# A two-layer attention and state-space kernel: the first batch's inner prelude moved into the second batch's attention heads, with a longer lead of its units, a top-two-of-four chosen by pairs, and row gathers issued two by two

## The chip, the cores and the metric

The kernel runs on one core of a Trainium2 chip as a single launch. The metric is device time in microseconds (us) of that core, the median of repeated runs. The engines are TensorE (PE in the profile; its weight loads are PEld), VectorE (DVE), ScalarE (ACT), GpSimd (POOL) and SyncE (SP, which here only issues DMAs). Each engine executes its own list of instructions in order and meets the others through semaphores.

## The reference, cut to what matters

The input is two batches of 512 tokens with 256 features. The first layer adds an attention that keeps 32 keys a token and a mixture of experts; the second, "inner" layer adds a selective state space and a gated MLP whose hidden values are made sparse two of four.

```python
x = L0_attn_x                                    # 2 x 512 x 256
xn = _layernorm(x)
x = x + attn(xn) + experts(xn)                   # 16 heads, top-32 mask; top 2 of 8 experts
xn = _layernorm(x)
x = x + ssm(xn) + mlp(xn)
...
def ssm(x):                                      # _L1_attn_ref
    xp = jnp.einsum('bld,de->ble', x, W_x)       # 256 -> 64 + 16 + 16
    dt_low, B_proj, C_proj = xp[..., :64], xp[..., 64:80], xp[..., 80:]
    dt = softplus(jnp.einsum('blr,rd->bld', dt_low, W_dt) + b_dt)
    A = -jnp.exp(A_log)                          # 256 x 16
    def step(h, inp):
        dt_t, Bp_t, C_t, x_t = inp
        h = jnp.exp(dt_t[..., None] * A) * h + (dt_t * x_t)[..., None] * Bp_t[:, None, :]
        return (h, jnp.einsum('bdn,bn->bd', h, C_t))
    ...                                          # over the 512 tokens
    return y + x * D_skip

def mlp(x):                                      # _L1_ffn_ref, I = 1024
    h = silu(x @ w_gate) * (x @ w_up)
    g = h.reshape(B, S, I // 4, 4)
    _, idx = jax.lax.top_k(jnp.abs(g), 2)        # the earlier one wins a tie
    ...                                          # only the two chosen of each four stay
    return h_sparse @ w_down
```

## The kernel before

The work goes through five stages on the profile's clock: norm and projections (0 to 40 us), sixteen index heads that make the top-32 mask (40 to 142), 23 blocks of expert rows (142 to 285), 32 attention heads, sixteen for each batch (286 to 558.5), and the inner layer (558.5 to 769). Floating-point products of 32 bits are made of three matmuls (`matmul3`, lines 57 to 59): each operand is split in a high and a low part, and the low part is a subtraction on DVE or POOL.

**The attention heads.** `heads(eng, step)` calls `step(h, u, before, now, after)` on each of PE, ACT and DVE. A step works on head h's second half and on the first half of h + 1 and the output of h − 1; `project` on PE makes the queries of head h + 2 into PSUM bank 0. Steady steps are in `Fori` loops, for batch 0 and batch 1 alike; the ends of a batch stand outside. POOL splits the query and output weights, one pair of heads an iteration (`split(i)`, made of `split_q` and `split_o`), and in its first iterations also splits pieces of the MLP's weights (`fw_h`, `fw_l`) and fetches by indirect DMA the expert rows of two of the eight token tiles after each of the iterations 0 to 3 (line 1121, two gathers a tile). From iteration 4 on POOL adds the fetched rows to the residual stream `acc`. After its last iteration POOL splits `w_x` and `w_dt` (lines 1142 and 1147). At the end of a batch `step` adds attention's output to `acc` (line 1356): batch 0's in the middle of the heads, batch 1's in the last step.

**The inner layer.** A prelude for each batch of 512 tokens: norm statistics (line 131), a root on ACT (`norm_root`, 142), scaling (151), transposes on PE (1543), the copy and the low part (`x_hi`, 1697, and `x_lo`, 1837), `project` with `w_x`, its copies (1702, 1703, 1842), `turn_bc` and `rows_of` (1708), `steps_of`, `absolute` (1715) and `positive` (1849), an exponential and a logarithm (1721, 1723) for softplus, their sum (`softened`, 1856), transposes (1579) and products (`inputs_of`, 1862). Then 32 units: one of sixteen states n of a batch b. A unit is `decay` on ACT (1732), `scale_inputs` on POOL and ACT, `feed` on PE, two scans over 512 tokens on DVE (1871), `turn_state` on PE (1646), `scale_state` on ACT and `add_state` on POOL and DVE (1511, 1886). `UNITS` orders them: `LEAD = 2` units of batch 0, then the batches in turn. Beside the units runs the MLP, eight tiles of 128 tokens, `NW = 4` units a tile: `gate` and `up` (PE), `silu` (1763), `product` (1895), `magnitude` (1770), `compare` (1904), `count` (1911 to 1919), `keep` (1926), `turn_hidden` and `turned` (1778), `lo_parts` (POOL), `down` (PE) and `residual` (1935). `close(b)` (1943) adds POOL's own sums of a batch.

The sort of before compares all six pairs of the four in three instructions of 768, 512 and 256 elements, and counts the wins in seven.

Of the kernel before, what the change touches and what calls it, by code (L numbers as in the profile page):

```python
# [15 lines left out]
F32 = mybir.dt.float32  # L16
F32R = mybir.dt.float32r
BF16 = mybir.dt.bfloat16
# [6 lines left out]
P = 128  # L25
# [41 lines left out]
def two_layers(nc, x, wq_idx, wk_idx, w_iw, wq, wk, wv, wo, w_router, e_weights,  # L67
# [30 lines left out]
    with ExitStack() as top:  # L98
# [843 lines left out]
        a_ready = sem("m_a_ready")  # L942
        with ExitStack() as c:
# [15 lines left out]
            y_pick = (xn, s("y_pick", [P, NT, D]))  # L959
# [38 lines left out]
            def heads(eng, step):  # L998
# [6 lines left out]
                for b in range(NB):  # L1005
                    step(b * H + 1, 1, b, b, b)
                    step(b * H + 2, 0, b, b, b)
                    with eng.Fori(1, H // 2 - 1) as i:
                        step(i * 2 + (b * H + 1), 1, b, b, b)
                        step(i * 2 + (b * H + 2), 0, b, b, b)  # L1010
# [8 lines left out]
            with nc.Block() as block:  # L1019
                @block.sync  # L1020
                def _(sp):
# [21 lines left out]
                    for b in range(NB):  # L1043
                        for i in range(0 if b else 1, H // 2):
# [8 lines left out]
                            elif n == PIECES:  # L1053
# [10 lines left out]
                def _(pool):  # L1064
# [12 lines left out]

                    def split(i, more=True):
# [34 lines left out]
                    FETCH = 4  # L1113
                    for u in range(2):
                        pool.wait_ge(y_out[u], 16 * ((BLOCKS - u) // 2))
                    pool.wait_ge(y_last, 16)
                    for i in range(FETCH):
                        split(i)
                        for j in range(i * NT // FETCH, (i + 1) * NT // FETCH):
                            for m in range(PICKS):  # L1120
                                pool.indirect_dma_start(
                                    y_pick[m][:, j, :], None, y_dram,
                                    bass.IndirectOffsetOnAxis(slot[:, j, m:m + 1], 0)).then_inc(y_in, 16)
                    for j in range(NT):
                        split(FETCH + j)
                        pool.wait_ge(y_in, 16 * NT * PICKS)
                        for m in range(PICKS):
# [5 lines left out]
                                                ALU.add))  # L1133
                    assert n[0] == Y_STEPS * NT
# [4 lines left out]
                    pool.wait_ge(wx_in, 16)  # L1139
                    split_hi(pool, w_xh[:, :, :], w_xs[:, :, :]).then_inc(wx_split, 1)  # L1140
                    pool.wait_ge(wx_split, 1)
                    pool.tensor_tensor(w_xl[:, :, :], w_xs[:, :, :], w_xh[:, :, :].bitcast(F32),
                                       ALU.subtract).then_inc(wx_split, 1)
                    pool.wait_ge(wd_in, 16)
                    split_hi(pool, w_dh[:, :], w_ds[:, :]).then_inc(wd_split, 1)
# [883 lines left out]
```

## Time and profile before

| what | number |
|---|---|
| median of 3 runs | 770.55 us (769.13 to 773.23) |
| the profiled execution | 770.63 us, its span 769.0 us |
| busy share of the span | PE 684.4 us (89%), DVE 596.1 (78%), ACT 430.4 (56%), POOL 328.5 (43%) |
| inner layer, 558.5 to 769 | 210.5 us |
| its prelude, 558.5 to 612 | 53.5 us: PE busy 32.67, DVE 23.39, ACT 30.59 |
| its units, 612 to 766.5 | 154.5 us: DVE busy 152.08, PE 130.59, ACT 119.37, POOL 111.28 |

The span runs from the first to the last instruction of the profiled execution; the time also holds what lies around it (1.63 us). Busy shares are averages over stages with different limits, so the stages are read one by one.

### The profile page before, as it was taken

To read this page: it belongs to the slowest core of one execution; us is meant where nothing else is said; L and a number is where in the kernel's file an instruction comes from. 1 tells how busy PE (TensorE), PEld (TensorE's weight loads), DVE (VectorE), ACT (ScalarE), POOL (GpSimd) and SP (SyncE) were. 2 spreads that over 40 slices of the span, in tenths; PEclk is the share of its full clock that TensorE was granted. 3 is DMA by queue.
4 is the path that set the end of the run, shared out by engine and by line. 5 is a ranking of instruction groups with operands and counts; after the bars stand their busy time and mean duration, and the time that the engine had idled before them with its cause. 6 is when DMAs were issued, how large, how long until landed. Compare 5 with 4: busy or idle time off the path is not lost. (4 is left out here: it accounts for less than half of the span.)

```text
span 769.0 us, 13902 instructions
## 1 busy us (share of the span) xinstructions
PE 684.4 (89%) x3862; PEld 556.1 (72%) x3863; DVE 596.1 (78%) x1441; ACT 430.4 (56%) x962; POOL 328.5 (43%) x495
## 2 busy tenths in 40 slices
PE   3899999699999988999999999999865698888875
PEld 2788888466666656888888888888743587777765
DVE  6379898755555538778888989888752699999997
ACT  2276666422222216555666566566536688888872
POOL 6011165300001106556566545522131277777775
PEclk9999999899999999999999999999976799999999
DMA  7234264011111112222111111210000000000001
GB/s 247 86 137 168 97 226 176 16 39 50 42 42 54 35 46 79 70 82 68 41 55 51 45 56 41 51 35 27 0 1 0 0 1 1 2 1 1 1 1 55
DMA packets 34973, 42.84 MB, mean 56 GB/s; under 512 B 4720, under 2 KB 31152, under 8 KB 33904
## 3 DMA queue, kind: packets, MB, share of 16 engines
q1 hardware_dynamic: 32336, 35.21, 14.3%
q0 software_dynamic: 2592, 7.08, 2.7%
q8 instruction: 22, 0.36, 0.2%
q14 instruction: 23, 0.19, 0.1%
HBM read 33.10 MB, written 9.18 MB: 55 GB/s over the span
## 5 line engine op out<-in xcount | busy, mean ns | idle before, releaser
L1245 ACT ACTIVATE sc<-sc,nmax 128x128 f32<-128x128 f32 (+3 forms) x128 | 71.5, 559 | 48.0 <-DVE nmax L1294 48.0
L807 PE MATMUL ps<-ew,xT 128*128 x184 | 84.3, 601 | 0.7 <-ACT xT L840 0.4
L1871 DVE TENSOR_TENSOR_SCAN hs<-da,ps 128x512 f32<-128x512 f32 x64 | 74.2, 1197 | 0.0
L64 POOL TENSOR_SCALAR wq_h<-wq_raw 128x256 fp32r<-128x256 f32 x48 | 19.9, 415 | 116.7 <-PE ps L59 64.8
L1303 DVE TENSOR_SCALAR sc<-sc,rrec 128x128 f32<-128x128 f32 (+3 forms) x128 | 63.2, 494 | 4.6
L1294 DVE CUSTOM_DVE_ANT_0 sc<-ps,index 128x128 f32<-128x128 f32 (+3 forms) x128 | 61.6, 484 | 4.5 <-PE ps L59 0.8
L771 POOL DMA_DIRECT2D y_scratch<-e_y x22 | 12.0, 546 | 123.2 <-DVE e_y L870 123.2
L1308 DVE TENSOR_TENSOR pT_l<-ps,pT_h 128x128 fp32r<-128x128 f32 (+3 forms) x128 | 61.7, 484 | 3.2 <-ACT pT_h L1238 0.9
L1238 ACT ACTIVATE pT_h<-ps 128x128 fp32r<-128x128 f32 (+3 forms) x128 | 55.0, 430 | 16.3 <-PE ps L1177 13.7
L589 DVE SCALAR_TENSOR_TENSOR index<-irelu,small,index 128x128 f32<-128x128 f32 (+3 forms) x128 | 63.4, 554 | 0.8 <-ACT irelu L565 0.2
L1502 POOL TENSOR_SCALAR xbt<-index,crow 128x256 f32<-128x256 f32 x96 | 48.0, 517 | 33.2 <-DVE index L1862 33.2
L57 PE MATMUL ps<-xnT_h,wq_h 128*128 128x512 f32 x128 | 54.1, 423 | 8.6 <-POOL wq_l L437 3.7
L1632 PE MATMUL ps<-ident,xbt 128*128 128x128 f32 x256 | 40.7, 283 | 21.0 <-DVE hs L1871 21.0
L807 PEld LDWEIGHTS ps<-ew,xT 128*128 128x128 f32 x184 | 33.7, 193 | 35.1 <-issue 35.1
L1177 PE MATMUL ps<-ident,sc 128*128 128x128 f32 x320 | 57.2, 277 | 1.9 <-DVE sc L1303 1.7
L565 ACT ACTIVATE irelu<-ps 128x128 f32<-128x128 f32 (+3 forms) x128 | 51.9, 437 | 11.1 <-PE ps L59 6.5
L1632 PEld LDWEIGHTS ps<-ident,xbt 128*128 128x128 f32 x256 | 27.8, 142 | 35.5 <-issue 25.9
L59 PE MATMUL ps<-xnT_h,wq_l 128*128 128x512 f32 x128 | 50.9, 398 | 0.0
L58 PE MATMUL ps<-xnT_l,wq_h 128*128 128x512 f32 x128 | 50.9, 398 | 0.0
L840 ACT ACTIVATE xT<-ps 128x256 f32<-128x256 f32 x23 | 8.8, 384 | 68.2 <-PE ps L797 68.2
L57 PE MATMUL ps<-kT_h,qT_h 128*128 128x128 f32 (+3 forms) x128 | 44.4, 347 | 2.8 <-DVE qT_l L1286 2.6
L817 PEld LDWEIGHTS ps<-ew,e_hT 128*128 128x128 f32 x184 | 34.9, 190 | 15.1 <-issue 11.5
(240 smaller groups left out, 2162.7 us busy)
## 6 DMA issues: line engine op xcount, KB each, us to landing
ew<-in_L_experts SPq DMA_DIRECT2D x8, 1536.0 KB, 6.7
wq_raw<-in_L_attn_wq SPq DMA_DIRECT2D x32, 128.0 KB, 2.2
wo_raw<-in_L_attn_wo SPq DMA_DIRECT2D x32, 128.0 KB, 2.2
slots_scratch<-zero_row SPq DMA_DIRECT2D x1, 2944.0 KB, 11.0
xg<-slots_scratch SPq DMA_DIRECT2D x23, 128.0 KB, 2.0
y_scratch<-e_y POOLq DMA_DIRECT2D x22, 128.0 KB, 2.0
wq_raw<-in_L_attn_wq_idx SPq DMA_DIRECT2D x16, 128.0 KB, 2.2
xg<-in_L_mlp SPq DMA_DIRECT2D x8, 256.0 KB, 2.7
```

The costliest lines, as they stand in the source:

```text
L57: pe.matmul(out, w_hi, x_hi, start=start, stop=False, **kw)
L565: act.activation(relu[:, j % NR, 0:width(j)], ps[:, 2 + j % NR, 0:width(j)], ACT.Relu).then_inc(relu_ready, 1)
L589: dve.scalar_tensor_tensor(index[:, j, 0:width(j)], relu[:, j % NR, 0:width(j)], small[:, j, bass.ds(h, 1)], index[:, j, 0:width(j)], ALU. ...
L807: last = pe.matmul(ps[:, bank, :], xT[:, u, k, :], ewf[:, bass.ds(e * WE + (at + k * HE), HE)], start=k == 0, stop=k == KD - 1)
L1177: last = pe.transpose(ps[:, PT0 + j % 2, n * P:(n + 1) * P], pr[:, u, j, n * P:(n + 1) * P], ident[:, :])
L1238: act.activation(pT_h[:, u, 0:j + 1, j * P:(j + 1) * P], ps[:, PT0 + j % 2, 0:width(j)].rearrange("p (c t) -> p c t", t=P), ACT.Copy).then ...
L1245: act.activation(pr[:, u, j, 0:width(j)], sc[:, u, j, 0:width(j)], ACT.Exp, bias=nmax[:, u, j:j + 1], scale=-1.0, accum_out=rowsum[:, u, j ...
L1294: dve.tensor_tensor_reduce(sc[:, u, j, 0:width(j)], ps[:, S0 + j % 2, 0:width(j)], index[:, b * TB + j, 0:width(j)], -SCALE, 3e38, ALU.add ...
L1303: dve.tensor_scalar(pr[:, u, j, 0:width(j)], pr[:, u, j, 0:width(j)], rrec[:, u, j:j + 1], None, ALU.mult).then_inc(pr_ready, 1)
L1308: dve.tensor_tensor(pT_l[:, u, 0:j + 1, j * P:(j + 1) * P], ps[:, PT0 + j % 2, 0:width(j)].rearrange("p (c t) -> p c t", t=P), pT_h[:, u, ...
L1632: last = pe.transpose(ps[:, DB + k, m * P:(m + 1) * P], xbt[:, p % RB, m, k * P:(k + 1) * P], ident[:, :])
L1871: dve.tensor_tensor_scan(hs[:, p % RH, k, :], da[:, p % RD, k, :], ps[:, DB + k, :], 0.0, ALU.mult, ALU.add).then_inc(s_scan, 1)
```

## The change

Four things change together.

1. Batch 0's inner prelude moves from the block behind the heads into the steps of batch 1's heads, H = 16: statistics at step H + 1, the root at H + 2, scaling at H + 3, then transposes, projection, `turn_bc`, `steps_of`, exponential (H + 10), logarithm (H + 11), `softened` (H + 12) and `turn_steps` with `inputs_of` (H + 13, H + 14). On each engine a piece stands behind the step's last turned block; on PE its result goes to bank 0, which `project` uses next, so `inner_read` makes `project` wait until ACT and DVE have read it. Batch 1's `Fori` loop is written out, and the loads of `w_x`, `w_dt`, `D_skip`, `A_log` and `b_dt` are issued earlier. Both gate halves of tile 0 move into the last step.
2. `LEAD` becomes 13, so the inner block begins with thirteen units of batch 0, and batch 1's prelude is spread over the units 0 to 10. Tiles of the MLP begin at unit `FIRST = 3`, five of four units and three of three.
3. The sort compares by pairs: greater, lesser and which in three instructions of 512 elements on 32-bit values, one that compares across the pairs, and three counts on 16-bit values.
4. The gathers are issued two by two, one tile's behind each of the two `split_o` of an iteration. The splits of `w_x` and `w_dt` move from behind POOL's last iteration to behind the first tile's sums (iteration 4).

```diff
@@ heads
-                    step(b * H + 1, 1, b, b, b)
-                    step(b * H + 2, 0, b, b, b)
-                    with eng.Fori(1, H // 2 - 1) as i:
...
+                    else:
+                        for i in range(H // 2 - 1):
+                            step(i * 2 + (b * H + 1), 1, b, b, b)
+                            step(i * 2 + (b * H + 2), 0, b, b, b)
@@ POOL
+                        fetching = isinstance(i, int) and i < FETCH
+                        if fetching:
+                            fetch(2 * i)
                         if more:
                             split_q(pool, i + 1, 0)
                         split_o(i, 1)
+                        if fetching:
+                            fetch(2 * i + 1)
...
-                        for j in range(i * NT // FETCH, (i + 1) * NT // FETCH):
-                            for m in range(PICKS):
-                                pool.indirect_dma_start(
-                                    y_pick[m][:, j, :], None, y_dram,
...
@@ PE in the heads
+                    def inner(h):
+                        if h in (H + 4, H + 5):
+                            turn_rows(pe, 0, h - H - 4)
+                        elif h == H + 6:
+                            project_inner(pe, 0)
+                        elif h == H + 7:
+                            turn_bc(pe, 0)
+                        elif h in (H + 8, H + 9):
+                            steps_of(pe, 0, h - H - 8)
+                        elif h in (H + 13, H + 14):
+                            turn_steps(pe, 0, h - H - 13)
+                    def inner_read(h):
+                        if h in (H + 4, H + 5):
+                            pe.wait_ge(xt_lo, h - H - 3)
...
+                        if isinstance(h, int) and h == NB * H:
+                            gate(pe, 0, 0, 0)
                         if before is not None:
                             output(h - 1, v)
+                        if isinstance(h, int) and h == NB * H:
+                            gate(pe, 0, 1, 2)
@@ ACT in the heads
+                        if h == H + 2:
+                            norm_root(act, 0, norm2)
...
+                        elif h == H + 10:
+                            softened_exp(act, 0)
+                        elif h == H + 11:
+                            softened_log(act, 0)
@@ the inner block
-            LEAD = 2
+            LEAD = 13
+            FIRST = 3
+            LENGTHS = (4, 4, 4, 4, 4, 3, 3, 3)
@@ compare and count
-                        for at, first, n in ((0, 0, 3), (3, 1, 2), (5, 2, 1)):
-                            dve.tensor_tensor(cmp[:, at:at + n, :],
...
+                        dve.tensor_tensor(srt[:, 1:3, :], a4[:, 0:4:2, :], a4[:, 1:4:2, :],
+                                          ALU.max).then_inc(s_cmp, 1)
+                        dve.tensor_tensor(srt[:, 0:4:3, :], a4[:, 0:4:2, :], a4[:, 1:4:2, :],
+                                          ALU.min).then_inc(s_cmp, 1)
+                        dve.tensor_tensor(cmp[:, 0:2, :], a4[:, 0:4:2, :], a4[:, 1:4:2, :],
+                                          ALU.is_ge).then_inc(s_cmp, 1)
+                        dve.wait_ge(s_cmp, 7 * i + 2)
+                        dve.tensor_tensor(cmp[:, 2:4, :], srt[:, 0:2, :], srt[:, 2:4, :],
+                                          ALU.is_ge).then_inc(s_cmp, 1)
...
+                        both = cmp[:, 2, :]
+                        dve.tensor_tensor(both, both, cmp[:, 3, :], ALU.add).then_inc(s_cmp, 1)
+                        dve.wait_ge(s_cmp, 7 * i + 5)
+                        of_pair = cmp[:, 2:3, :].broadcast_to([P, 2, G])
+                        dve.tensor_tensor(win[:, :, :], of_pair, cmp[:, 0:2, :],
+                                          ALU.subtract).then_inc(s_cmp, 1)
+                        dve.tensor_tensor(cmp[:, 0:2, :], cmp[:, 0:2, :], of_pair,
+                                          ALU.add).then_inc(s_cmp, 1)
@@ DVE's units
                         scan(p)
+                        if p == FIRST + 7:
+                            for g in range(2):
+                                inputs_of(dve, 1, g)
                         if p > 0:
                             add_state(p - 1)
...
+                        if p == 0:
+                            norm_scale(dve, 1, norm2)
+                            product(0, 0)
+                            product(0, 1)
+                        if p == 1:
+                            compare(0)
+                        if p == 2:
+                            for g in range(2):
+                                x_lo(dve, 1, g)
+                            count(0)
+                            keep(0)
+                            product(1, 0)
+                        if p == FIRST:
+                            projected_lo(dve, 1)
+                        if p == FIRST + 3:
+                            for k in range(CH):
+                                positive(dve, 1, k)
+                        if p == FIRST + 4:
+                            softened(dve, 1)
```

POOL's list at its first iteration among the heads, before: `wo` and `wq` are the output and query weights, `fw` the MLP's, line 1121 the gathers.

```order
L64 TENSOR_SCALAR wq_h<-wq_raw 128x256
L437 TENSOR_TENSOR wq_l<-wq_raw,wq_h 128x256
L64 TENSOR_SCALAR wo_h<-wo_raw 128x256
L1072 TENSOR_TENSOR wo_l<-wo_raw,wo_h 128x256
L1100 CAST fw_h<-xg 128x4x128
L1102 TENSOR_TENSOR fw_l<-xg,fw_h 128x4x128
L1121 DMA xn<-y_scratch,slot 128x256
L1121 DMA y_pick<-y_scratch,slot 128x256
L1121 DMA xn<-y_scratch,slot 128x256
L1121 DMA y_pick<-y_scratch,slot 128x256
L64 TENSOR_SCALAR wq_h<-wq_raw 128x256
L437 TENSOR_TENSOR wq_l<-wq_raw,wq_h 128x256
```

The same place now (line 1243 is the gather, and `dt` holds what `y_pick` held).

```order
L64 TENSOR_SCALAR wo_h<-wo_raw 128x256
L1235 TENSOR_TENSOR wo_l<-wo_raw,wo_h 128x256
L1243 DMA xn<-y_scratch,slot 128x256
L1243 DMA dt<-y_scratch,slot 128x256
L64 TENSOR_SCALAR wq_h<-wq_raw 128x256
L437 TENSOR_TENSOR wq_l<-wq_raw,wq_h 128x256
L64 TENSOR_SCALAR wo_h<-wo_raw 128x256
L1235 TENSOR_TENSOR wo_l<-wo_raw,wo_h 128x256
L1243 DMA xn<-y_scratch,slot 128x256
L1243 DMA dt<-y_scratch,slot 128x256
L1274 CAST fw_h<-xg 128x4x128
L1276 TENSOR_TENSOR fw_l<-xg,fw_h 128x4x128
```

Two of the four gathers, which all stood between the weights' piece and the next `wq_h`, now stand ahead of the first `wq_h`.

ACT's list at the logarithm of batch 0, before, behind the heads (`index` holds softplus's values, `da` is the first unit's decay).

```order
L1721 ACT_TABLE_LOAD
L1721 ACTIVATE index<-index 128x2x512
L1723 ACT_TABLE_LOAD
L1723 ACTIVATE index<-index 128x2x512
L1732 ACT_TABLE_LOAD
L1732 ACTIVATE da<-dt,a_neg 128x512 x4
```

Now, in step H + 11 (line 1445 is the last turned block of that step, 1452 the next head's exponentials):

```order
L1445 ACTIVATE pT_h<-ps 128x4x128
L1071 ACT_TABLE_LOAD
L1071 ACTIVATE index<-index 128x1024
L1452 ACT_TABLE_LOAD
L1452 ACTIVATE sc,rowsum<-sc,nmax 128x128
L1452 ACTIVATE sc,rowsum<-sc,nmax 128x256
```

The logarithm and the two table loads around it stand between two pieces of a head; the exponential is one step ahead, where its table is already there.

DVE's list at the first scans, before (1904 to 1926 are tile 0's sort, 1895 products, 1871 scans).

```order
L1916 TENSOR_TENSOR index<-index 128x256
L1917 TENSOR_TENSOR index<-index 128x256
L1918 TENSOR_TENSOR index<-index 128x256
L1919 TENSOR_TENSOR index<-index 128x256
L1926 SCALAR_TENSOR_TENSOR f_hid<-index,f_hid 128x256 x4
L1895 TENSOR_TENSOR f_hid<-sil,ps 128x512
L1871 SCALAR_TENSOR_TENSOR hs<-da,ps 128x512 x2
```

The first scans now, at the start of the inner block (131 to 151 are batch 1's norm, 2009 scans, 2033 products, 2045 the first compare):

```order
L131 BN_STATS stats<-acc 128x6 x4
L134 BN_AGGR mv<-stats 128x2 x4
L136 TENSOR_SCALAR std<-mv 128x4
L2009 SCALAR_TENSOR_TENSOR hs<-da,ps 128x512 x2
L148 RECIPROCAL rstd<-std 128x4
L151 TENSOR_SCALAR xn<-acc,mv,rstd 128x256 x4
L2033 TENSOR_TENSOR f_hid<-sil,ps 128x512 x2
L2009 SCALAR_TENSOR_TENSOR hs<-da,ps 128x512 x2
```

The scans of unit 0 stood behind both preludes and tile 0's sort; now only batch 1's norm statistics stand ahead of them in the inner block.

## Rows read from the trace of the kernel before

**Rows 1.** Windows: start:end, length, busy PE, PEld, DVE, ACT, POOL (instructions), PEclk, DMA share, GB/s

```profile
441.07:545.47 104.40, 104.04 (x676) 92.56 (x675) 92.36 (x287) 65.44 (x182) 41.91 (x69) 1.00 0.14 39
558.50:612.00 53.50, 32.67 (x114) 23.82 (x114) 23.39 (x49) 30.59 (x42) 14.18 (x18) 0.71 0.00 0
612.00:766.50 154.50, 130.59 (x910) 111.08 (x910) 152.08 (x250) 119.37 (x221) 111.28 (x124) 0.99 0.02 5
```

**Rows 2.** Timeline of PE, heads: start, us, line, tiles, [idle before <-releaser]

```profile
324.77 0.50 PE L57 MATMUL ps<-xnT_h,wq_h 128*128 128x512 f32 x1 [1.25 <-POOL wq_l L437]
...
375.80 0.48 PE L57 MATMUL ps<-xnT_h,wq_h 128*128 128x512 f32 x1
...
432.25 0.48 PE L57 MATMUL ps<-xnT_h,wq_h 128*128 128x512 f32 x1
...
433.73 0.38 PE L1177 MATMUL ps<-ident,sc 128*128 128x128 f32 x2
...
441.07 0.48 PE L57 MATMUL ps<-xnT_h,wq_h 128*128 128x512 f32 x1
```

**Rows 3.** Timeline of POOL in the heads: gathers, splits

```profile
322.51 0.95 POOL L1121 DMA_INDIRECT y_pick<-y_scratch,slot  x1 [0.30 <-issue]
...
323.99 0.72 POOL L437 TENSOR_TENSOR wq_l<-wq_raw,wq_h 128x256 fp32r<-128x256 f32 x1
...
374.46 0.74 POOL L437 TENSOR_TENSOR wq_l<-wq_raw,wq_h 128x256 fp32r<-128x256 f32 x1
...
546.25 0.36 POOL L64 TENSOR_SCALAR w_xh<-w_xs 128x192 fp32r<-128x192 f32 x1 [0.18 <-issue]
...
547.84 0.72 POOL L1147 TENSOR_TENSOR w_dl<-w_ds,w_dh 64x256 fp32r<-64x256 f32 x1
```

**Rows 4.** The page's costliest groups: busy, mean ns | idle before, releaser

```profile
L64 POOL TENSOR_SCALAR wq_h<-wq_raw 128x256 fp32r<-128x256 f32 x48 | 19.9, 415 | 116.7 <-PE ps L59 64.8
```

**Rows 5.** Timelines of DVE and ACT in the heads

```profile
433.19 1.41 DVE L1356 TENSOR_TENSOR acc<-ps,acc 128x256 f32<-128x256 f32 x4
...
529.96 0.62 ACT L1245 ACTIVATE sc<-sc,nmax 128x384 f32<-128x384 f32 x1 [1.48 <-DVE nmax L1294]
```

**Rows 6.** Timelines of ACT, PE and DVE: last head and prelude

```profile
553.97 1.28 ACT L142 ACT_TABLE_LOAD   x1
...
554.70 0.35 PE L57 MATMUL ps<-wo_h,oT_h 128*128 128x256 f32 x1 [1.50 <-DVE oT_l L1316]
...
557.01 1.41 DVE L1356 TENSOR_TENSOR acc<-ps,acc 128x256 f32<-128x256 f32 x4
...
558.84 1.40 DVE L131 BATCH_NORM_STATS2 stats<-acc 128x6 f32<-128x256 f32 x4 [0.33 <-PEq L1019]
...
586.58 1.06 ACT L1723 ACTIVATE index<-index 128x1024 f32<-128x1024 f32 x1
```

**Rows 7.** Timeline of PE in the inner prelude: the projection with `w_x`

```profile
562.74 0.71 PE L57 MATMUL ps<-xnT_h,w_xh 128*96 128x512 f32 x1 [2.64 <-DVE xnT_l L1837]
...
564.96 0.63 PE L59 MATMUL ps<-xnT_h,w_xl 128*96 128x512 f32 x1
```

**Rows 8.** Timelines of DVE and POOL in the units

```profile
611.94 2.33 DVE L1871 TENSOR_TENSOR_SCAN hs<-da,ps 128x512 f32<-128x512 f32 x2
...
617.76 1.89 DVE L1904 TENSOR_TENSOR index<-f_mag 128x768 bf16<-128x768 f32 x3
...
623.17 0.28 DVE L1911 TENSOR_TENSOR index<-index 128x256 bf16<-128x256 bf16 x1
...
623.22 1.92 POOL L1511 TENSOR_TENSOR own<-own,wq_raw 128x512 f32<-128x512 f32 x1
...
626.02 2.32 DVE L1871 TENSOR_TENSOR_SCAN hs<-da,ps 128x512 f32<-128x512 f32 x2
...
765.75 0.69 DVE L1943 TENSOR_TENSOR acc<-acc,own 128x512 f32<-128x512 f32 x1 [0.50 <-POOL own L1511]
```

**Rows 9.** Groups of DVE by line, 605:769: count | busy, mean ns | idle

```profile
L1916 DVE TENSOR_TENSOR index<-index 128x256 bf16<-128x256 bf16 x8 | 9.2, 1146 | 0.3
```

More of the change, by code:

```diff
@@ new lines, in project_inner, with turn_bc @@
+        def project_inner(pe, b):
+            pe.wait_ge(wx_split, 2)
+            pe.wait_ge(xt_lo, 2 * b + 2)
+            for k in range(KD):
+                last = matmul3(pe, ps[0:XR, XP[b], :], w_xh[:, k, :], w_xl[:, k, :],
+                               xnT_h[:, k, b * S:(b + 1) * S], xnT_l[:, k, b * S:(b + 1) * S],
+                               k == 0, k == KD - 1)
+            last.then_inc(xp_ps, 1)
+        def turn_bc(pe, b):
+            pe.wait_ge(s_bc, b + 1)
+            for m in range(TB):
+                last = pe.transpose(ps[:, CT[b], 2 * NS * m:2 * NS * (m + 1)],
+                                    bc[b][R:XR, m * P:(m + 1) * P], ident[R:XR, R:XR])
+            last.then_inc(c_ps, 1)
@@ new lines, in steps_of, with turn_steps @@
+        def steps_of(pe, b, k):
+            pe.wait_ge(wd_split, 2)
+            pe.wait_ge(dl_lo, b + 1)
+            pe.wait_ge(c_ready, b + 1)
+            matmul3(pe, ps[:, DT[b][k], :], w_dh[:, k * P:(k + 1) * P],
+                    w_dl[:, k * P:(k + 1) * P], dl_h[:, b * S:(b + 1) * S],
+                    dl_l[:, b * S:(b + 1) * S], True, True).then_inc(dt_ps, 1)
+        def turn_steps(pe, b, g):
+            pe.wait_ge(s_dt, b + 1)
+            for m in range(2):
+                for k in range(CH):
+                    last = pe.transpose(
+                        ps[:, DT[b][g], (2 * m + k) * P:(2 * m + k + 1) * P],
+                        dt[:, b, k, (2 * g + m) * P:(2 * g + m + 1) * P], ident[:, :])
+            last.then_inc(dtt_ps, 1)
@@ new lines, in _ @@
+                        if p == 1:
+                            up(pe, 1, 0, GU + 1)
+                        if p == 2:
+                            gate(pe, 1, 1, GU)
+                            project_inner(pe, 1)
+                            up(pe, 1, 1, GU + 1)
+                        if 0 in phases and more:
+                            gate(pe, t + 2, 0, GU)
+                        if 1 in phases and more:
+                            if t == 0:
+                                pe.wait_ge(c_ready, 2)
+                            up(pe, t + 2, 0, GU + 1)
@@ new lines, in _ @@
+                        if 2 in phases and more:
+                            gate(pe, t + 2, 1, GU)
+                        if 3 in phases and more:
+                            if t == 0:
+                                pe.wait_ge(s_relu, 3)
+                            if t == 1:
+                                pe.wait_ge(s_xdt, 3)
+                            up(pe, t + 2, 1, GU + 1)
+                        if p == FIRST:
+                            pe.wait_ge(s_prod, 4)
+                            turn_bc(pe, 1)
```

602 lines of the change are left out of this document (310 added, 292 removed).

## The prediction, made before the changed kernel ran

> **What bounds the kernel now.** I read the windows by stage first. In the attention heads of batch 1 PE is busy 104.04 of 104.40 us at a granted clock of 1.00, while DVE is busy 92.36 and ACT 65.44: PE bounds them, and thirteen heads take 104.40, so 8.03 each [rows 1]. In the inner prelude no engine is full (PE 32.67, DVE 23.39, ACT 30.59 of 53.50) and PE's clock is 0.71: a chain through PE, ACT and DVE bounds it. In the units DVE is busy 152.08 of 154.50 and bounds them. Second I read the timelines where PE waits. At 324.77 it waited 1.25 for POOL's `wq_l`, and twice more, 17.5 us apart, for the same time [rows 2].
>
> **Gathers.** POOL issues four gathers at 0.95 with 0.30 before each, so 1.25 a gather, and `wq_l` then ends at 324.71 [rows 3], where PE would have been ready at 324.77 − 1.25 = 323.52 [rows 2]. Two gathers fewer in that place bring `wq_l` to 322.2, so the wait goes with 1.3 to spare. The two that move ahead are covered by POOL's own idle time, 116.7 us over 48 splits, 2.4 each, most of it spent waiting for PE [rows 4]. Three waits go: −3.75. Without that cover the waits would stay, 0.
>
> **The splits of `w_x` and `w_dt`.** They take from 546.25 to 548.56, 2.31 us, in POOL's idle end [rows 3]. In iteration 4 they stand ahead of a `wq_l` that now ends at 375.20, and PE takes it up at 375.80 [rows 2, 3]: 0.6 spare, so PE waits 2.31 − 0.6: +1.7, between 0 and 2.3.
>
> **Batch 0's prelude in the heads.** PE has no gap, so its own pieces count in full: the six 512-column matmuls of a projection took 432.25 to 433.73, 1.48 [rows 2]; `project_inner` is six such, `steps_of` six, and `turn_rows` and `turn_steps` are four times four transposes, which I take at 0.5 a group, above the 0.38 shown for two, with 0.4 for `turn_bc`: 1.48 + 1.48 + 2.0 + 0.4 = 5.4. For DVE and ACT there is slack. The four residual additions of batch 0, 1.41 on DVE, stood in the head from 432.25 to 441.07, 8.82 us, 0.79 above the 8.03 of the others, so DVE's slack is about 0.6 [rows 1, 2, 5]. ACT waits 1.48 for DVE before its third exponential [rows 5]. Statistics (1.40 for four, [rows 6], and 0.5 that I allow for their aggregates) cost 1.9 − 0.6 = 1.3; scaling, again four of 256, with a reciprocal 1.5 − 0.6 = 0.9; `softened`, 1024 elements, which I take at 1.2 from the 1.41 for four times 256, costs 0.6. The root is two table loads of 1.28 and 0.2, 2.8 − 1.5 = 1.3. The exponential, 1.06, needs no load and lies inside the 1.48: nothing, and 1.06 if another piece has used that up. The logarithm with its two loads is 1.28 + 1.06 + 1.28 = 3.6 − 1.5 = 2.1 [rows 6]. The copies and low parts (0.6 to 0.7 each) lie beside PE's pieces. `project` now waits in six steps until bank 0 is read, and behind it stands the whole next head; I count nothing for it, since the output and two scores lie between, but it is part of the upper bound. Sum: 5.4 + 1.3 + 0.9 + 0.6 + 1.3 + 2.1 = 11.6. The bounds are PE's pieces alone, 5.4, and no slack at all, 11.6 + 3 × 0.6 + 2 × 1.5 + 1.06 = 17.5. I take 11.6, since the residual additions are the nearest case and half of them showed. Writing the loop out I cost at nothing: the head from 432.25 is straight code too, and its surplus is the additions.
>
> **End of the heads.** PE waited 1.50 before the last output [rows 6]; `gate(0,0)`, 1.48, fills that. DVE no longer scales between output and residual, whose 1.41 ended at 558.42; the output ends at 556.4, its matmuls starting 0.12 apart, so the residual ends at 557.8: −0.6.
>
> **The inner layer.** Before, it ran from 558.84 [rows 6] to 766.44 [rows 8], 207.6, and the first scan stood at 611.94 [rows 8]. The 154.5 from there to the end are DVE's list, and stay. What DVE did ahead of 611.94 and does now among the units is added: tile 0's sort, as 1.9 for the compares and 2.85 for the counts (623.17 to 626.02, [rows 8]) and 1.3 for keeping (four of 256, by the 1.41 of [rows 5]), 6.0; three products of 512 elements at 0.6 (0.69 with the next one's overlap, [rows 8]), 1.8; and batch 1's prelude, 1.9 + 1.5 + two low parts 1.2 + 0.6 + two `positive` 1.4 + 1.2 + two products 1.2 = 9.0. Batch 0's share of DVE's work and all the gaps of the prelude are gone.
>
> The sort's form: three compares took 1.9 for 1536 elements a lane; four of 512 are 2.45. The counts took 2.85, of which one instruction of 256 elements took 1.15 on average, where its equal took 0.28 [rows 8, 9]; POOL's addition ran from 623.22 for 1.92 in that place. Seven counts at 0.26 are 1.8, so contention c is 2.85 − 1.8 = 1.05 a tile. Three counts of 256, 512 and 512 elements are 0.2 + 0.35 + 0.35, with 0.1 for their waits 1.0. With the same c a tile goes from 4.75 to 2.45 + 1.0 + 1.05 = 4.5, so −0.25 each, −2.0 for eight. If c goes, it is −10.4; if it doubles, +6.4. No row shows the new form beside POOL's additions. I keep c, since the same POOL instructions stand at the same units, and c is nearest to what the rows show.
>
> The Trainium skill, page SBUF — State Buffer, section Who interferes with whom, states that a VectorE instruction with two SBUF inputs and a GpSimd instruction that reads SBUF exclude each other for the whole instruction of whichever started first. This trace agrees: 1.15 against 0.28. By that rule eleven such instructions a tile (sort and keep) are liable where fourteen were, which as an estimate scales c to 0.83 and the sum to 748; but longer compares on 32-bit values meet POOL oftener, and that is the second rival below.
>
> New waits on DVE: the first scan waits for its decay and feed (0.5); scaling batch 1 waits for a root that stands on ACT behind four decays and two scalings; products wait for silu behind a table load of 1.28 [rows 6]; two compares wait for ACT's magnitudes, which stand behind `rows_of` or the copies; `softened` waits for the logarithm. I count one us each for six, less than one table load, so +6.5 in all, between 0 and 13. ACT was busy 119.37 of 154.50 [rows 1], and about two thirds of the 30.59 of the prelude's window move in beside it (the first units' decays, a batch's copies, exponential and logarithm, table loads), 140 of about 178: full enough for such waits, not for a bound.
>
> Tail: the last tile has three units, so all 24 matmuls of `down` stand after the last scan's `turn_state`, at 0.12 apart 2.9, with 0.5 of transposes 3.4. Against it the first `close` leaves its place, where DVE waited for POOL as it does at the second (0.50, [rows 8]); I count 1.0 for it from the 2.4 of idle in the window: +2.4.
>
> Sum: 154.5 + 6.0 + 1.8 + 9.0 − 2.0 + 6.5 + 2.4 = 178.2, so 178.2 − 207.6 = −29.4.
>
> **All together.** −3.75 + 1.7 + 11.6 − 0.6 − 29.4 = −20.5. The profiled execution took 770.63, 0.08 above the median, so the time is 770.6 − 20.5 = **750.1**.
>
> **The rivals.** (1) *Contention goes*: the three short counts miss POOL's additions. 750 − 8.4 = 742. For it: fewer instructions; against it: POOL's work per unit is the same. (2) *Contention doubles*: each of four compares meets one of POOL's instructions (half an addition of 1.92 is 0.96, and 0.26 each doubles c). 750 + 8.4 = 758. For it: the compares of before show 1.89 for three, hardly above their uncontended price, so there is room to get worse; against it: that they did not meet POOL before at that place. (3) *Slack is used up*: heads 5.9 longer and the new waits double, 750 + 5.9 + 6.5 = 762. For it: a PE without gaps; against it: the 0.79 for 1.41. (4) *The other side: PE's clock falls in the heads.* In the prelude, after an idle of 2.64, six 512-column matmuls started 0.444 apart (562.74 to 564.96 for five, [rows 7]) where they start 0.247 apart at the clock 1.00 [rows 2]; that window's mean clock is 0.71 [rows 1]. A head would then be 8.03 × 1.8 = 14.4, 6.4 more. It decides from 20.5 / 6.4 = 3.2 heads; over 0.5% slower from 3.8 heads; six heads give 788. For it: root, logarithm and six bank-0 reads put new waits into ten heads. Against it: PE's waits of 1.25 left the clock at 1.00 [rows 1, 2]. The Trainium skill, page TensorE: Matmul & The Clock Gate, Part 1, states that PE is throttled unless kept busy, which speaks for this rival wherever the inserted waits join. (5) *The move brings nothing*: the first units starve because ACT's decays, tables and batch 1's steps hold DVE as the old prelude did; 20 of the 53 us of gaps stay, about 770.
>
> **Chances and range.** Forecast (745 to 755) 0.50, rival 1 0.16, rival 2 0.17, rival 3 0.07, rival 4 0.05, rival 5 0.05. The range from 741 to 762 takes in the first four and leaves out 0.10, with part of their tails. A measurement of this kernel tells 0.5%, 3.9 us, from no change. Faster by more than that are the first four cases, 0.90; within it rival 5, 0.05; slower rival 4, 0.05.
>
> **What would show it.** Right: no PE wait for `wq_l` up to 360 and one of about 1.7 near 375; batch 1's heads together some 12 longer at a clock of 1.00, the longest one at the logarithm; the first scan within 3 us of the inner block's start; DVE over 95% busy from there, idle there some 9 in all; a last residual 3 to 4 after the last `turn_state`; sorts of 4.5 a tile. Wrong: a clock below 1.00 in the heads, a DVE that waits long for decays among the first thirteen units, or sorts far from 4.5.

## The result, and the profile after

| | before | changed |
|---|---|---|
| median | 770.52 us (769.13 to 773.23, 4 runs) | 762.57 us (759.6 to 763.18, 4 runs) |
| the profiled execution, its span | 770.63, 769.0 | 762.93, 761.3 |
| first head's projection to the start of the inner layer | 286.38 to 558.84: 272.5 | 285.21 to 570.39: 285.2 |
| inner layer, to DVE's last instruction | 207.6 | 570.39 to 758.57: 188.2 |

The ratio is 0.990 [0.9879, 0.9922]. The change is worth 8.0 us; 20.5 were forecast, and 762.57 lies 0.6 above the range. In the two profiled executions the heads took 12.7 us more, where the prediction's terms for them sum to 8.95, and the inner layer 19.4 less, where 29.4 was forecast. The heads began 1.2 earlier in this execution; over the profiles below this moment lies between 284.2 and 287.6.

The windows of the changed kernel (columns as in [rows 1]): batch 1's heads, a piece of the head behind the logarithm, the first units, the other units.

```profile
441.00:549.00 108.00, 101.68 (x648) 89.01 (x647) 91.45 (x275) 70.76 (x183) 41.18 (x66) 0.98 0.12 34
531.00:535.00 4.00, 4.00 (x13) 3.13 (x13) 2.98 (x10) 2.44 (x7) 1.23 (x2) 0.57 0.00 0
570.40:612.00 41.60, 31.43 (x171) 24.92 (x172) 39.13 (x59) 34.02 (x60) 30.16 (x38) 0.89 0.00 1
612.00:758.60 146.60, 122.92 (x811) 106.41 (x810) 138.17 (x206) 105.99 (x192) 96.71 (x105) 0.93 0.01 5
```

PE is no longer busy all through the heads, and its clock, 0.98 over the first window and 0.57 over the second, is no longer 1.00 throughout. In the inner layer DVE is the full engine from the start, busy 39.13 of 41.60 and then 138.17 of 146.60: the chain of the old prelude is gone, as forecast.

PE's timeline in the changed kernel: the one wait for `wq_l` that answers to the three of [rows 2], the starts of projections around the root's head, and the wait and the matmuls at the logarithm.

```profile
374.61 0.50 PE L57 MATMUL ps<-xnT_h,wq_h 128*128 128x512 f32 x1 [1.50 <-POOL wq_l L437]
...
439.98 0.47 PE L57 MATMUL ps<-xnT_h,wq_h 128*128 128x512 f32 x1
...
450.49 0.33 PE L1378 MATMUL ps<-ident,sc 128*128 128x128 f32 x1 [2.44 <-DVE sc L1528]
450.59 0.47 PE L57 MATMUL ps<-xnT_h,wq_h 128*128 128x512 f32 x1
...
459.94 0.47 PE L57 MATMUL ps<-xnT_h,wq_h 128*128 128x512 f32 x1
...
530.77 0.33 PE L1378 MATMUL ps<-ident,sc 128*128 128x128 f32 x1 [2.47 <-DVE sc L1528]
530.87 0.47 PE L57 MATMUL ps<-xnT_h,wq_h 128*128 128x512 f32 x1
531.18 0.39 PE L58 MATMUL ps<-xnT_l,wq_h 128*128 128x512 f32 x1
...
532.15 0.63 PE L58 MATMUL ps<-xnT_l,wq_h 128*128 128x512 f32 x1
...
540.82 0.47 PE L57 MATMUL ps<-xnT_h,wq_h 128*128 128x512 f32 x1
```

The head with the root took 450.59 − 439.98 = 10.6 instead of 8.0, with a wait of 2.44 in it, and the one with the logarithm (520.12 to 530.87) 10.75, with 2.47. Behind the latter the granted clock fell to half (0.50 from 532 to 534, the lower of its two levels, 1.2 GHz): a 512-column matmul lasts 0.63 where it lasted 0.39 one microsecond earlier, and that head took 9.95. What PE waits for is DVE's normalising of the scores, `sc`, and DVE there waits for ACT's first exponential, which stands behind the logarithm and its two table loads:

```profile
529.71 0.40 ACT L1452 ACTIVATE sc<-sc,nmax 128x128 f32<-128x128 f32 x1
...
530.23 0.16 DVE L1526 RECIPROCAL rrec<-rowsum 128x1 f32<-128x1 f32 x1 [3.34 <-ACT sc L1452]
```

DVE's groups in the inner layer of the changed kernel; L2074 is keeping and answers to L1926 (x32, 13.1 us busy, mean 468 ns before), L2062 is a count and answers to [rows 9].

```profile
L2074 DVE SCALAR_TENSOR_TENSOR f_hid<-f_cmp,f_hid 128x256 f32<-128x256 bf16 x32 | 16.8, 584 | 0.1
L2049 DVE TENSOR_TENSOR f_cmp<-f_mag 128x512 bf16<-128x512 f32 x8 | 7.6, 948 | 0.0
L2053 DVE TENSOR_TENSOR f_cmp<-index 128x512 bf16<-128x512 f32 x8 | 7.6, 948 | 0.0
L2062 DVE TENSOR_TENSOR f_cmp<-f_cmp 128x512 bf16<-128x512 bf16 x8 | 7.0, 870 | 0.3
L151 DVE TENSOR_SCALAR xn<-acc,mv,rstd 128x256 f32<-128x256 f32 x4 | 2.8, 746 | 0.0
```

With overlap counted once, the eight sorts kept DVE busy for 37.8 us before and 41.2 now (4.7 and 5.2 a tile), keeping for 13.1 and 16.8. The timelines of POOL and DVE show why, in the second tile and in a steady one.

```profile
605.35 0.68 DVE L2049 TENSOR_TENSOR f_cmp<-f_mag 128x512 bf16<-128x512 f32 x1
605.46 2.78 POOL L1743 TENSOR_TENSOR kT_l<-xn,kT_h 128x1024 fp32r<-128x1024 f32 x1 [1.18 <-ACT xn L1935]
605.95 2.83 DVE L2053 TENSOR_TENSOR f_cmp<-index 128x512 bf16<-128x512 f32 x1
...
660.40 0.28 DVE L2059 TENSOR_TENSOR f_cmp<-f_cmp 128x256 bf16<-128x256 bf16 x1
660.42 1.41 POOL L1736 TENSOR_TENSOR own<-own,xg 128x512 f32<-128x512 f32 x1
660.71 1.41 DVE L2062 TENSOR_TENSOR f_cmp<-f_cmp 128x512 bf16<-128x512 bf16 x1
...
662.04 0.41 DVE L2064 TENSOR_TENSOR f_cmp<-f_cmp 128x512 bf16<-128x512 bf16 x1
```

Of two equal counts the one beside POOL's addition lasts 1.41 and ends 0.3 behind it, the other 0.41. The fourth compare, 0.68 elsewhere, lasts 2.83 beside POOL's low parts and ends 0.5 behind them.

Over all of DVE's instructions in the inner layer, duration less the shortest of the same line and shape adds up to 13.3 us before and 22.3 now; I call this the *excess*. Before, seven counts (L1916), each behind a pause of 0.03 or 0.04 in which DVE waits for its own earlier result, hold 6.8 of it. Now fourteen instructions lengthened by more than 0.3 hold 16.1, and at each of them POOL's instruction had begun first. Four of them stand behind such a pause, as the count at 660.71 does, and one behind a wait of 1.5 for ACT; the other nine, the compare at 605.95 among them, follow the instruction before them with no pause.

### The profile page after: what moved, and what is told of

Its sections match the earlier page's. It is cut to its first block and busy times, and to the rows that moved or that the text cites. A ratio compares the mean times of both kernels' runs of the same rounds, so it can differ in the third digit from the quotient of the medians.

```text
span 761.3 us, 13583 instructions
## 1 busy us (share of the span) xinstructions
PE 684.5 (90%) x3862; PEld 558.2 (73%) x3863; DVE 605.4 (80%) x1417; ACT 429.0 (56%) x963; POOL 332.5 (44%) x495
## 5 line engine op out<-in xcount | busy, mean ns | idle before, releaser
L1798 PE MATMUL ps<-ident,xbt 128*128 128x128 f32 x256 | 42.8, 296 | 22.8 <-POOL xbt L1727 10.6
L1727 POOL TENSOR_SCALAR xbt<-index,crow 128x256 f32<-128x256 f32 x96 | 52.1, 561 | 14.0 <-POOLq L1182 12.9
L1798 PEld LDWEIGHTS ps<-ident,xbt 128*128 128x128 f32 x256 | 30.6, 150 | 35.6 <-issue 25.0
L1378 PEld LDWEIGHTS ps<-ident,sc 128*128 128x128 f32 x320 | 37.5, 141 | 21.1 <-DVE sc L1528 14.9
L64 POOL TENSOR_SCALAR wo_h<-wo_raw 128x256 fp32r<-128x256 f32 x32 | 14.0, 439 | 78.1 <-issue 58.1
## 6 DMA issues: line engine op xcount, KB each, us to landing
slots_scratch<-zero_row SPq DMA_DIRECT2D x1, 2944.0 KB, 10.9
```

Of the source, the lines that this page charges most:

```text
L1378: last = pe.transpose(ps[:, PT0 + j % 2, n * P:(n + 1) * P], pr[:, u, j, n * P:(n + 1) * P], ident[:, :])
L1727: pool.tensor_scalar(xbt[:, p % RB, m, :], xdt[:, j, :], crow[:, j, n:n + 1], 1.0, ALU.mult, ALU.mult).then_inc(xbt_pool, 1)
L1798: last = pe.transpose(ps[:, DB + k, m * P:(m + 1) * P], xbt[:, p % RB, m, k * P:(k + 1) * P], ident[:, :])
```

## The experiments

Twelve kernels. Each was timed in turns with the kernel before on the same chip; the ratio is to that kernel. Differences to the changed kernel are between medians of different sessions, in which the kernel before took 769.3 to 770.8; a single us between such medians says nothing. Each kernel left one profile, of one execution. The diffs are cut to what the argument needs, those of numbers 1, 3, 6, 7, 8 and 12 to an outline.

**1. The old sort in the changed kernel.**

```diff
-   max, min, is_ge, is_ge across; three counts
+   is_ge x3 (768, 512, 256); seven counts        # as before
```

> The changed kernel with the sort of before (six comparisons in three instructions, seven counts), all else as changed. In the changed kernel DVE's sort, keep and scaling instructions are together some 20 us longer than the shortest ones of their form, against 10.5 us before. Theory A (lock-out by the pairs): VectorE instructions with two SBUF inputs and POOL's exclude each other, and the pairs' form with its four 32-bit compares and its waits on its own results meets POOL oftener; then this kernel is 3 to 5 us faster than the changed one, about 758. Theory B (lock-out by the schedule): the new order of units and tiles moves POOL's work against DVE's, whatever the form; then the old form is hit as often, 762 to 764. Theory C: the missing time is DVE waiting, not blocked; then no difference beyond the forms' own 0.2 us a tile, 761 to 764 with the excess of the sort's instructions unchanged at about 8.6 as before.

Measured: 765.68 us (764.44 to 768.52), 0.9939 [0.9914, 0.9963]; excess 23.7. Theory A falls: the old form is blocked as much in the new schedule, and the kernel is 3.1 slower, not faster, which is above all three ranges; its inner layer took 191.4 against 188.2.

**2. The sort by pairs alone, in the kernel before.**

> The kernel before with the sort by pairs alone. Theory A (the pairs meet POOL oftener): 773 to 775, the excess of sort and keep growing from 10.5 to 15 us or more. Theory B (the schedule does it): the excess stays near 10.5 and the form gains its own uncontended 0.2 us a tile, 768 to 770. My forecast before the result: 2 us faster than before.

Measured: 771.10 us (769.0 to 773.68), 1.0012 [0.9993, 1.0031]; excess 14.1 against 13.3. No gain and no loss, where 2 us had been forecast; what the form gains uncontended is below what this resolves. The schedule, not the form, made the excess (B).

**3. The gathers as before, in the changed kernel.**

```diff
-                        fetch(2 * i)          # behind split_o(i, 0)
-                        fetch(2 * i + 1)      # behind split_o(i, 1)
+                        split(i); fetch(2 * i); fetch(2 * i + 1)
```

> The changed kernel with the four gathers of an iteration together again behind the weights' piece. The forecast counted 3.75 us for two by two. From the changed profile I read less: three waits of 1.25 are gone, but the first two heads are 0.96 and 0.92 longer and the three heads in question only 1.1 shorter each. If that reading is right this kernel is 2 to 3 us slower than the changed one, 764.5 to 765.5; by the forecast 766; if the two by two brings nothing, 762.5.

Measured: 766.16 us (764.67 to 771.95), 0.9953 [0.9929, 0.9977], 3.6 slower than the changed kernel. In the two profiles the difference up to the projection that waits for the `w_x` splits is 1.7: three heads of 9.51 or 9.52 took 8.34 to 8.38, but the second and third went from 7.22 and 7.97 to 8.19 and 8.89, behind the two gathers that now stand ahead. The medians agree with the forecast, the profiles with half of it; in this profile the head behind the root also took 10.8 against 9.35, by PE's clock and not by the gathers.

**4. POOL's additions left out.**

```diff
-                        pool.tensor_tensor(own[:, b, :, :], own[:, b, :, :], hcs[p % RC],
-                                           ALU.add).then_inc(y_pool, 1)
+                        pool.sem_inc(y_pool, 1)
```

> The changed kernel without POOL's additions of the upper two token blocks' state outputs (32 instructions of 128x512; that part of the result is left out, the semaphores stay). By lock-out (A or B) DVE's count behind its own wait and its keep fall back to their shortest: 6 to 10 us faster than the changed kernel, 752 to 757. By theory C (waits) under 2 us, 760 to 763.

Measured: 762.11 us (755.7 to 763.85), 0.9895 [0.9866, 0.9925]. The result lacks POOL's sums. The profiled execution, the one of 755.7, has an excess of 10.6 and an inner layer of 179.7, 8.5 shorter; the other four executions took 760.8 to 763.9, and no profile shows why. The excess moved as lock-out says, the median did not; alone this is inconclusive.

**5. POOL held back behind the sort; nothing left out.** `s_cmp` counts a tile's seven sort instructions and `s_sparse` its four of keeping: POOL's low parts wait for the next tile's compares, and its additions for that tile's counts or keeping.

```diff
+                        sorting = t is not None and t + 1 < NT
+                        if p == 2:
+                            pool.wait_ge(s_sparse, 4)
+                        if sorting and 3 in phases:
+                            pool.wait_ge(s_sparse, 4 * (t + 1) + 4)
+                        elif sorting and 2 in phases:
+                            pool.wait_ge(s_cmp, 7 * (t + 1) + 7)
                         if p > 0:
                             add_state(p - 1)
...
+                            if sorting:
+                                pool.wait_ge(s_cmp, 7 * (t + 1) + 4)
                             lo_parts(t)
```

> The changed kernel, with POOL held back where DVE sorts: its low parts of a tile wait until the next tile's compares are done, and its addition in a unit with counts or keeping waits until these are done. Nothing is left out. In the changed profile DVE's sort, keep and scaling are 19.6 us longer than their shortest forms, 10.1 beside POOL's additions and 4.3 beside its low parts; before it was 10.7 in all. If lock-out is the missing ten (theory B), those two go and POOL's new waits lie in its idle time: 8 to 13 us faster than the changed kernel, 750 to 755. If the missing time is in the waits of the chain (theory C), or POOL's delay comes back as late inputs, no gain or a loss: 761 to 768.

Measured: 751.82 us (748.77 to 755.97), 0.9763 [0.9726, 0.98], 10.8 faster than the changed kernel; excess 8.0; inner layer 177.8; its heads take 285.2, as in the changed kernel. Its timelines of DVE and POOL in a steady tile, and two of its groups of DVE:

```profile
657.50 0.42 DVE L2068 TENSOR_TENSOR f_cmp<-f_cmp 128x256 bf16<-128x256 bf16 x1
657.95 0.42 DVE L2071 TENSOR_TENSOR f_cmp<-f_cmp 128x512 bf16<-128x512 bf16 x1
658.29 0.41 DVE L2073 TENSOR_TENSOR f_cmp<-f_cmp 128x512 bf16<-128x512 bf16 x1
658.63 2.32 DVE L2018 TENSOR_TENSOR_SCAN hs<-da,ps 128x512 f32<-128x512 f32 x2
658.79 1.28 POOL L1736 TENSOR_TENSOR own<-own,xg 128x512 f32<-128x512 f32 x1 [1.02 <-DVE f_cmp L2073]
```

```profile
L2083 DVE SCALAR_TENSOR_TENSOR f_hid<-f_cmp,f_hid 128x256 f32<-128x256 bf16 x32 | 11.7, 426 | 0.1
L2071 DVE TENSOR_TENSOR f_cmp<-f_cmp 128x512 bf16<-128x512 bf16 x8 | 3.8, 474 | 0.3
```

The count that lasted 1.41 lasts 0.42, POOL's addition lies beside a scan and delays nothing, and keeping takes 426 ns, where it took 468 before and 584 in the changed kernel. This decides for B.

**6. A copy in place of batch 0's logarithm in the heads.**

```diff
-            act.activation(soft[b], soft[b], ACT.Ln, bias=1.0).then_inc(s_soft, 1)
+            act.activation(soft[b], soft[b], ACT.Copy).then_inc(s_soft, 1)      # b == 0
```

> The changed kernel with a copy in place of batch 0's logarithm in the heads (softplus of batch 0 is left out in part; no table loads around it). The forecast priced the logarithm at 2.1 us, ACT's surplus over its slack. In the changed profile the head with it took 10.75 and the next 9.95 instead of 8.0, and PE's granted clock falls to half for some 3 us behind a wait of 2.47 there. If the clock's fall is part of the price: 3.5 to 4.5 us faster than the changed kernel, 758 to 759. If the surplus alone is the price: 2.1 us, 760.5. If the heads would make it up later: no difference.

Measured: 759.04 us (757.04 to 763.66), 0.9841 [0.9814, 0.9867], 3.5 faster than the changed kernel; the result lacks the logarithm. In its profile, of the slowest of the six executions (763.66), the two heads take 8.00 and 8.38 instead of 10.75 and 9.95. So the piece costs 2.7 in its own head and up to 1.6 more in the next.

**7. The last tile's `down` ahead of the last transposes.**

```diff
+                        if p == NU - 1:
+                            down(t, 0)
+                            down(t, 1)
                         turn_state(p, 1)
                         turn_state(p, 0)
...                                                # the old places leave the last unit out
```

> The changed kernel with the last tile's two halves of down ahead of the last unit's transposes on PE. The forecast counted 3.4 us for DVE's wait there, and the changed profile shows 3.65 before the last residual. If that wait is on the path: 2.5 to 3.5 us faster than the changed kernel, 759 to 760. If the last transposes are then late by the matmuls ahead of them: under 1 us.

Measured: 765.50 us (762.42 to 770.73), 0.9924 [0.9897, 0.9951]: no gain, rather 3 us slower. PE's and DVE's timelines at the end of its profiled execution, the slowest of the six (770.73):

```profile
758.50 0.39 PE L57 MATMUL ps<-fw_h,kT_h 128*128 128x256 f32 x1 [2.11 <-POOL kT_l L1743]
...
759.50 0.41 PE L57 MATMUL ps<-fw_h,kT_h 128*128 128x256 f32 x1
...
763.17 0.42 DVE L2086 TENSOR_TENSOR acc<-ps,acc 128x256 f32<-128x256 f32 x1 [4.59 <-PE ps L59]
```

`down` waits for POOL's low parts of that tile, which end only there; the transposes now stand behind it, and after that wait most of its matmuls last 0.41 instead of 0.28, at a clock of 0.62 from 758.5 to 763. Both theories had overlooked POOL.

**8. The splits of `w_x` and `w_dt` in four places.**

```diff
-                        if j > 0:
-                            continue
+                        if j == 0:                 # w_xh; w_xl at 1, w_dh at 2, w_dl at 3
```

> The changed kernel with the four instructions that split w_x and w_dt apart, one behind each of the first four tiles' sums, instead of all behind the first. The forecast counted 1.7 us for them, 0.6 spare at each place; the changed profile shows a wait of 1.50 of PE at 374.6. Each is 0.36 to 0.72, so at most 0.1 a place remains: 1.3 to 1.7 us faster than the changed kernel, 761. If the wait at 374.6 comes from the sums alone: no difference.

Measured: 761.89 us (758.65 to 767.64), 0.9904 [0.9872, 0.9936]. The wait of 1.50 is gone (that head takes 7.99 instead of 9.75), but 0.7 between medians is within their scatter.

**9. Numbers 5 and 8 together.**

> POOL held back behind the sort (as in b1_pool_after_sort, 751.8) and the splits of w_x and w_dt in four places (as in b4_wx_in_four). If the wait of 1.50 of PE at 374.6 goes and nothing takes its place: 750 to 751, the fastest of all. If it comes back as another wait: 751.5 to 752.5.

Measured: 751.61 us (749.58 to 755.04), 0.9766 [0.9732, 0.98], the fastest here, not to be told from number 5.

**10. The old sort with POOL held back, in the changed kernel.**

> The changed kernel with the sort of before and POOL held back behind it. With the lock-out taken away the two forms should differ by their own length alone: the old form is 1.81 and 1.8 a tile against 2.45 and 0.98, by my rows 0.2 longer, 1.5 us over eight tiles, so 753 to 754. If the pairs save more than that (in a1_old_sort they saved 3.1), 755; if their 32-bit compares cost more, 751.

Measured: 752.54 us (749.55 to 755.35), 0.9776 [0.9744, 0.9809]; excess 8.8. With POOL held back the two forms cannot be told apart by time. In the two profiles it is the old form whose inner layer is the shorter, 173.9 against 177.8, with DVE idle for 10.1 against 14.7.

**11. POOL held back in the kernel before**, by the same waits at its units of `NW = 4`.

> The kernel before with nothing changed but POOL held back behind the sort. Its excess beside POOL was 10.7 us, 6.8 of it beside additions. If lock-out is the cause there too: 764 to 766. If POOL's held additions come late for the close of a batch, or DVE waits elsewhere: 768 to 771. The rest of the change, at equal lock-out, is then this time less b1_pool_after_sort's 751.8.

Measured: 761.14 us (757.79 to 762.38), 0.9879 [0.9847, 0.9911], below the 764 to 766 expected; excess 4.6. Eight us were there to be had without the change; and with POOL held back in both, the rest of the change is worth about 761.1 − 751.8 = 9.3.

**12. A copy in place of batch 0's root in the heads.**

```diff
-            act.activation(part, part, ACT.Sqrt).then_inc(s.std, 1)
+            act.activation(part, part, ACT.Copy).then_inc(s.std, 1)      # batch 0, second norm
```

> The changed kernel with a copy in place of batch 0's square root in the heads (no table loads there; batch 0's scaling is by the variance, that part of the result is left out). The forecast priced the root at 1.3 us: 2.8 of ACT less the 1.48 that ACT idles before its third exponential. In the changed profile the head with the root took 10.61 instead of 8.0, and the next 9.35. Theory D (that idle is no slack: the first exponential, which the root delays, is what DVE and then PE wait for): the head falls back to 8.0 to 8.3, 2.3 us or more faster than the changed kernel, and 1.5 more in executions whose clock falls behind that wait: 758.5 to 760. By the forecast's price: 761.3. Three runs of the changed kernel lie within 1 us of 762.6 and one at 759.6, so the head in the profile decides rather than the median.

Measured: 757.04 us (756.6 to 758.44), 0.9837 [0.9813, 0.986], 5.5 faster than the changed kernel (its session's kernel before was 1.3 faster too); the result lacks the root. Its projections around that head:

```profile
438.85 0.47 PE L57 MATMUL ps<-xnT_h,wq_h 128*128 128x512 f32 x1
...
446.82 0.48 PE L57 MATMUL ps<-xnT_h,wq_h 128*128 128x512 f32 x1
...
456.39 0.47 PE L57 MATMUL ps<-xnT_h,wq_h 128*128 128x512 f32 x1
```

The head is back to 7.97, 2.65 less, as theory D has it. The next head, which holds the scaling, stays long without the root: 9.57. The rest of the 5.5 is not in this profile. In some executions that next head is longer by the clock: of the ten profiles with the root in the heads it took 9.3 at a clock of 1.00 in four (the changed kernel's among them) and 10.8 to 10.9 at about 0.84 in six (number 9's among them).

## Why the prediction was wrong

**The step that failed most** is "I keep c, since the same POOL instructions stand at the same units": contention was sized at 1.05 a tile in the sort, and to keeping and to batch 1's scaling it gave none. The same POOL instructions stand at the same units, but at another moment of each. The excess of the sorts rose from 9.2 to 13.2, that of keeping from 1.9 to 5.6, and that of scaling (L151) from nothing to 1.4. Of the excess beside POOL, before, 6.8 us stood beside additions and 3.9 beside input scaling; now 10.1 stand beside additions, 4.3 beside low parts, 3.3 beside input scaling and 1.9 beside the skip terms, among them most of the scaling's 1.4. The excess grew by 9.0, and the inner layer missed its forecast by 10.0. Number 5 gave back 10.8 by moving POOL alone, and its inner layer of 177.8 is the 178.2 of the sum; partly by chance, since it trades excess for 14.7 of waiting where the changed kernel has 10.9. Rival 2 came nearest, but the sort's contention grew by less than half, not to double, the rest is in keeping and scaling, and the mechanism is another: numbers 1 and 2 show that the pairs' form as a whole is not blocked more than the old one.

**The sort's own length** is the second term: −2.0 was counted. Less their excess, the eight sorts take 28.5 us before and 28.0 now, and 28.5 and 28.0 again in the profiles of numbers 10 and 5, so the form saves 0.5. The times of numbers 1, 2 and 10 (3.1, −0.3 and 0.7) cannot resolve that. **The waits in the units**: DVE's idle time in the inner layer is 10.9, where the sum counted 11.3 (6.5 + 3.4 and the rest of the 2.4).

The rule cited ahead of the result (the Trainium skill, SBUF — State Buffer, Who interferes with whom) agrees with these rows: 1.41 beside an addition, 0.41 without, and scans, which read one operand from PSUM, unchanged at 2.32 beside the same addition. The estimate of 748, which scaled c by the count of such instructions, pointed the wrong way: POOL had begun first at each of the fourteen, so what matters is what POOL has ready while DVE is at the instruction before. A wait of DVE for its own result lets POOL in, but stands ahead of four of them only.

**ACT's slack in the heads.** "ACT waits 1.48 for DVE before its third exponential" was taken as room for the root and the logarithm. The first exponential stands ahead of it, and DVE's normalising and PE's transposes wait for that one (3.34 and 2.47 at the logarithm). The root cost 2.6 instead of 1.3 and the logarithm 2.7 instead of 2.1 (numbers 12 and 6). The exponential, which does lie in the room (its head took 7.99), cost nothing, as forecast. Statistics cost 0.6 instead of 1.3 in a head already lengthened to 8.82, scaling 1.35 instead of 0.9, and the heads with PE's pieces 4.0 where 5.4 was counted. From 430 on PE waits for `sc` alone, so the waits for bank 0, counted at nothing, did cost nothing here.

**PE's clock** was a rival with whole heads at half speed, and a clock below 1.00 in the heads was to show the forecast wrong. In small it is part of the result: behind the waits at the root and the logarithm it fell in some executions, for part of one head, some 1.5 us each time. Behind the logarithm it did so in nine of the ten profiles that have it (heads of 9.9; the tenth, number 8, has 8.38 at 1.00), behind the root in six of ten. Rows 1, cited for the waits of 1.25, begin behind the last of them; the clock was 1.00 there too (324 to 333, before). How much of the scatter between executions this makes is not shown: the kernel before, without these pieces, scatters from 767.5 to 774.8 in one session. The Trainium skill, TensorE: Matmul & The Clock Gate, Part 1, has the clock fall when PE idles; 0.57 in the window 531 to 535 agrees.

**The gathers**: three waits gone as forecast, but the two that moved ahead were not free in the first heads: POOL's idle time of 2.4 a split is an average, and the first split of `wq_h` now starts right behind a gather (291.95). Net 1.7 in the profiles and 3.6 in the medians, against 3.75. **The splits**: a wait of 1.50 against 1.7. **Tail**: 3.65 against 3.4. **End of the heads**: from the last projection to the inner layer it took 21.3 against 21.1 before, where −0.6 was forecast.

Together: in the inner layer 9.0 of excess and 1.5 of the sort's own length, less 0.4 of waits, for its 10.0. In the heads 3.8: 1.6 up to batch 1's heads, nearly all by the gathers, and 2.2 from there on, where root, logarithm, scaling, the clock and the end cost some 4 more than counted, statistics and PE's pieces some 2 less. Less the 1.2 ahead of the heads this makes the 12.4 between 750.1 and 762.6 within the scatter.

## What to carry to other kernels

When a move changes which instructions of VectorE and GpSimd meet, contention is not carried over from the old trace: for each row of VectorE instructions with two SBUF operands ask what GpSimd has ready just ahead of them, where VectorE waits for itself above all. Hold the engine that has idle time back with a semaphore, so that its work lies beside instructions that it does not lengthen, here the scans. An engine's idle time in a loop is slack only for pieces that stand between what it waits for and what waits for it.

## What the runs showed of the hardware

A back-to-back row of VectorE instructions with two SBUF operands can keep GpSimd out as well: its low parts, 2.35 us undisturbed (750.65), took 4.06 to 4.09 beside four compares in four tiles of the changed kernel (655.00 in the first). In two others (605.46, 732.94) they got in between two compares, took 2.78 and 2.52, and the compare behind them lasted 2.83. A table load of 1.28 is followed by its function at once (526.04, 527.33), so the pair around the logarithm costs 2 × 1.28 and no more. One wait of 2.5 us in a stage that is otherwise full can halve TensorE's clock for the matmuls behind it: it did behind the root in six profiles, and not in four others whose heads run the same code there.
